# A two-layer decoder on eight cores: splitting slots, dense constants and last-layer queries put elsewhere in the order

## Chip, cores and metric

One Trainium2 chip, all 8 cores. The metric is the device time of the slowest core in microseconds (us). The input is a batch of 2 sequences of 512 tokens of width 1024; four cores share a sequence. In the first layer each of them computes all 512 rows of its sequence, in the last attention and behind it only its own 128 rows. No core talks to another.

## What is computed

Each of the two layers is attention, cross attention and feed-forward, with a residual add and a layer norm after each:

```python
x = layernorm(x + L0_attn(x))     # 32 heads of 32, rotary, causal; adds gated attention to 10 adapter rows
x = layernorm(x + L0_xattn(x))    # q = clip(round(x / s1 + z1), 0, 255); the same of the context; (q1 - z1) @ (q2 - z2) * s1 * s2
x = layernorm(x + L0_ffn(x))      # x @ W.T + b, and 4 active of 16 low-rank experts (r = 8), mixed by
                                  # softmax(log(prior + 1e-12) + x @ router_W.T + router_b)
x = layernorm(x + L1_attn(x))     # 32 query heads over one key/value head, ALiBi bias, causal
x = layernorm(x + L1_xattn(x))    # scores of x @ Wq + bq with ctx @ Wk + bk; mixes rows of the context
x = layernorm(x + L1_ffn(x))      # rows quantised to 8 bits, SwiGLU, quantised again
```

Most float32 products are done as three half-precision matmuls. Each operand is split into a half-precision value ("hi") and the half-precision rest ("lo"), and the product is hi·hi + hi·lo + lo·hi.

## The kernel before

The program has three stages, each closed by a barrier of all engines: the first attention (`stage_attention0`, to 307 us), the first layer's other parts (`stage_dense`, from 307 to 427 us) and the second layer (`stage_layer1`, from 427 us). Inside a stage every engine runs a list of instructions written out by hand. They wait for each other by semaphores, and an engine that waits holds up all that stands behind it on that engine. PE is TensorE, DVE VectorE, ACT ScalarE, POOL GpSimd and SP SyncE; SP issues most DMAs.

**First attention.** Time is a count of slots `s`; each engine has one loop over the slots, and tables say what it does in which. A group of four heads (`lg`) takes 16 slots, a round. In slots 0 to 15 the queries, keys and values of group 0 are projected (`project`, line 317; token tile i in slots 4i to 4i+3); from slot 16 on a head's scores are taken in each slot beside the projection of the next group. A finished tile is evacuated from PSUM by ACT (lines 486, 487) with the lo part of the values by DVE (line 76), rotated by POOL (lines 726 to 734), and turned by PE (line 344) in slots 10 (tiles 0 and 1) and 18 (tiles 2 and 3) of its group. ACT and DVE then split the turned block (`qk_hi` line 491, `qk_lo`), and scores wait for that: those of slots 16 to 19 for the first half, those from slot 20 on for the second.

Beside this ACT and DVE prepare other operands:
- `weights` (line 480): the hi parts of the next group's weights, in four portions. `W_FIRST` has the slots for group 1, whose four loads SP issues at the start; DVE makes the lo parts one slot later (`first_weights`), and POOL reloads a portion's buffer for group 2 three slots later.
- `piece(n, h)` (ACT line 502, DVE lines 627 and 629): half `h` of piece `n` of the context, quantised. `PREP_AT` gives the slots, DVE is one slot behind ACT. A piece is loaded by SP (`load_piece`, line 247) into one of two buffers; piece n+2 is loaded when piece n is done, and its issue stands `LOADS` = 4 slots behind the second half of piece n. The first piece needs the constants of the quantisation (DVE lines 652 to 657), made from four scalars in memory.

**Dense stage.** The tiles of the output projection, the quantised cross attention and the feed-forward follow each other in `SEQ`: proj 0, proj 1, proj 2, quant 0, proj 3, quant 1, ffn 0 and so on, numbered n. For each n PE multiplies, DVE adds the residual out of PSUM and normalises (lines 1132, 784 to 800, with POOL's power in line 811), and one or two places later PE turns the rows (`turn`, line 909), ACT evacuates them and DVE quantises or splits (`rows_turned`, lines 1095 and 1097). `MID[n]` names the rows that are turned between the halves of tile n, `END[n]` those behind it. PE starts tile n when DVE has emptied the banks of tile n-2. Two preparations for the feed-forward stand between the tiles: the splits of the experts' matrices `wx` and `bT` (`EXPERTS_AT` = 3: ACT lines 1013 and 1014, POOL lines 1154 and 1157) and `counts` (`COUNTS_AT` = 4: eleven small steps of DVE, lines 1065 to 1076, each waiting for the one ahead of it, with a logarithm by ACT, line 1010, after the first).

**Second layer.** PE makes the queries in eight groups of 16 float32 matmuls (line 1354), four groups to a PSUM bank. ACT writes the hi part of a bank (`qT_h`, line 1520), DVE the lo part. The scores read the queries stacked as hi, hi, lo over three times 32 partitions (`qS`), which DMAs copy there: SP the two hi parts (line 1325, 8 copies of 32 KB for each bank), POOL the lo part (line 1801, 4 copies). Between the banks stand rows of `w_xq` that ACT and DVE split for later use (`rows_hi`, `rows_lo`, lines 1512 and 76). SP loads 4 MB of `w_xq` ahead of these copies and 4 MB of `w_o1` between those of the two banks. The first score (line 1381) waits for all 12 copies of the first bank, and DVE's loop over the heads (line 1621) begins when its list has come to it.

Of the kernel before, what the change touches and what calls it, by code (L numbers as in the profile page):

```python
# [20 lines left out]
ALU = mybir.AluOpType  # L21
ACT = mybir.ActivationFunctionType
# [9 lines left out]
NH, HD = 32, 32  # L32
# [52 lines left out]
def stage_attention0(nc, m, d):  # L85
    with ExitStack() as ctx:
# [99 lines left out]
        W_FIRST, W_AT = (5, 9, 10, 11), (1, 5, 7, 10)  # L186
        LOADS = 4

        PIECES = 2 * KT
        AT_FIRST = 4  # L190
        PREP_AT = {(12, 13, 15, 18)[n]: ((n, 0), (n, 1)) for n in range(AT_FIRST)} | \
# [33 lines left out]
        with nc.Block() as block:  # L225
# [334 lines left out]
            def _(dve):  # L560
# [89 lines left out]
                dve.wait_ge(q_in, 16 * 4)  # L650
                for out, src in ((m.q1_inv, m.q1_scale), (m.q2_inv, m.q2_scale)):
                    dve.reciprocal(out[:, :], src[:, :]).then_inc(q_step, 1)
                for out, src in ((m.q1_off, m.q1_zp), (m.q2_off, m.q2_zp)):
                    dve.tensor_scalar(out[:, :], src[:, :], -1.0, 128.0, ALU.mult, ALU.add).then_inc(q_step, 1)
                dve.tensor_tensor(m.q_scale[:, :], m.q1_scale[:, :], m.q2_scale[:, :], ALU.mult).then_inc(q_step, 1)
                dve.wait_ge(q_step, 5)
                dve.scalar_tensor_tensor(out=m.q_off[:, :], in0=m.q1_off[:, :], scalar=float(C), in1=m.q2_off[:, :],
                                         op0=ALU.mult, op1=ALU.mult).then_inc(q_step, 1)
                for s in range(SLOTS):
# [31 lines left out]
                    if s - 1 in W_FIRST:  # L691
                        first_weights(1, W_FIRST.index(s - 1))
                    for part in PREP_AT.get(s - 1, ()):
                        piece(*part)
# [123 lines left out]
def stage_dense(nc, m, d):  # L818
    with ExitStack() as ctx:
# [30 lines left out]
        scaled = sem("scaled")  # L850
# [15 lines left out]
        COUNTS_AT, EXPERTS_AT = 4, 3  # L866
# [5 lines left out]
        with nc.Block() as block:  # L872
# [108 lines left out]
            def _(act):  # L981
# [25 lines left out]
                for n, (layer, t) in enumerate(SEQ):  # L1007
                    if n == COUNTS_AT:
                        act.wait_ge(set_step, 1)
                        act.activation(prior[:, :], prior[:, :], ACT.Ln).then_inc(ln_done, 1)  # L1010
                    if n == EXPERTS_AT:
                        act.wait_ge(operands, 16 * 3)
                        act.activation(wx_h[:, :, :], wx, ACT.Copy, scale=WS).then_inc(x_hi, 1)
                        act.activation(bT_h[:, :], bT, ACT.Copy, scale=WS).then_inc(x_hi, 1)
                    if layer == "ffn":
                        act.wait_ge(r_step, 5 * t + 2)
                        act.activation(e[:, :], logit[:, :], ACT.Exp, bias=nm[:, 0:1]).then_inc(r_exp, 1)  # L1017
                    if n in MID:
                        rows_turned(MID[n])
                    if layer == "ffn":  # L1020
                        act.wait_ge(z_turned, t + 1)
                        act.activation(zT_h[:, :], ZT[:, 0:P], ACT.Copy).then_inc(z_hi, 1)
                    if n in END:
                        rows_turned(END[n])
# [7 lines left out]
            def _(dve):  # L1032
# [70 lines left out]
                for n, (layer, t) in enumerate(SEQ):  # L1103
                    p = n % 2
                    if n == COUNTS_AT:
                        counts()
# [4 lines left out]
                    if layer == "ffn":  # L1111
                        router_lo(t)
                    if n in END:
                        rows_turned(END[n])
# [36 lines left out]
            def _(pool):  # L1151
                def scaled_lo(out, src, hi, done):

                    pool.tensor_scalar(src, src, WS, 0.0, ALU.mult, ALU.add).then_inc(scaled, 1)
                    scales[0] += 1
                    pool.wait_ge(scaled, scales[0])
                    pool.tensor_tensor(out, src, hi, ALU.subtract).then_inc(done, 1)

                scales = [0]
# [14 lines left out]
                for n in range(LAST + 1):  # L1174
                    if n == LAST:
                        rows_saved(*SEQ[n - 1])
                    ln.pool_root(pool, n)
                    if n:
                        if n == LAST:
                            rows_saved(*SEQ[n])  # L1180
                        else:
                            rows_saved(*SEQ[n - 1])
                    if n == EXPERTS_AT:
                        scaled_lo(bT_l[:, :], bT, bT_h[:, :], x_lo)
                    if n == EXPERTS_AT - 1:

                        pool.wait_ge(x_hi, 2)
                        scaled_lo(wx_l[:, :, :], wx, wx_h[:, :, :], x_lo)
# [5 lines left out]
def stage_layer1(nc, m, d, out):  # L1194
    with ExitStack() as ctx:
# [115 lines left out]
        with nc.Block() as block:  # L1311
            @block.sync
            def _(sp):
# [5 lines left out]
                for h in range(2):  # L1319
# [3 lines left out]
                    for j in range(G):  # L1323
                        for z in range(2):
                            sp.dma_start(qS[z * HD:(z + 1) * HD, j, fours(h), :], qT_h[j * HD:(j + 1) * HD, fours(h), :])\
                                .then_inc(q_stacked[h], 16)
# [178 lines left out]
            def _(act):  # L1505
# [11 lines left out]
                rows_hi(0, 2)  # L1517
                for h in range(2):
                    act.wait_ge(q_ready, h + 1)
                    act.activation(qT_h[:, fours(h), :], four(WO[h][:, :]), ACT.Copy, scale=QS).then_inc(kvq_hi, 1)  # L1520
                    if h == 0:
                        rows_hi(2, POOL_ROWS[0])
# [61 lines left out]
            def _(dve):  # L1584
# [21 lines left out]
                rows_lo(0, 2)  # L1606
                for h in range(2):
                    dve.wait_ge(kvq_hi, 3 + h)
                    split_lo(dve, qT_l[:, fours(h), :], four(WO[h][:, :]), QS, qT_h[:, fours(h), :]).then_inc(kvq_lo, 1)
                    if h == 0:  # L1610
                        rows_lo(2, POOL_ROWS[0])
# [327 lines left out]
```

## Time and profile before

| | |
|---|---|
| median of 3 runs | 601.55 us (599.99 to 607.91) |
| the profiled execution | 600.8 us |
| its span on the slowest core, core 5 | 599.0 us |
| spans of the other cores | 585.8 to 595.2 us |
| PE busy | 515.8 us, 86% of the span |
| DVE, ACT, POOL busy | 74%, 57%, 43% |
| granted TensorE clock, mean of core 5 | 0.945 |

The profiled execution's own time is 1.8 us above its span. The profile is read by stretches: in most of them PE is over 90% busy, and what an edit is worth is read where PE sits idle, from the time at which the next matmul starts and from what released it. The granted clock is a share of 2.4 GHz; 0.5 is the lower of its two levels, 1.2 GHz.

### The profile page before, as it was taken

How to read it: one execution, taken by the hardware profiler on the slowest of the kernel's cores; microseconds unless marked ns; L12 is line 12 of the kernel's file. 1: busy time of each engine (PE TensorE's matmuls, PEld its weight loads, DVE VectorE, ACT ScalarE, POOL GpSimd, SP SyncE). 2: the span in 40 equal slices, each digit the busy share in tenths (PEclk: the TensorE clock that was granted, in tenths of full speed). 3: DMA queues.
4: the chain of work that ended last, by engine and by line, in shares of the span. 5: the costliest groups of instructions: out<-in, count | busy, mean ns of one | idle time of the engine just before them, and what ended most of it. 6: DMA issues, size and time to landing. Idle time of an engine off the chain costs nothing. (4 is left out here: it accounts for less than half of the span.)

```text
span 599.0 us, 13159 instructions; the slowest of 8 cores (585.8 to 599.0 us)
## 1 busy us (share of the span) xinstructions
PE 515.8 (86%) x4798; PEld 313.1 (52%) x4798; DVE 444.6 (74%) x1122; ACT 339.9 (57%) x814; POOL 254.6 (43%) x324
## 2 busy tenths in 40 slices
PE   4566999999999999978989699989968797888972
PEld 1233556565656565633435355555856574884431
DVE  3558989898989898857556888786458795875665
ACT  4337979797979796766414212331249893756120
POOL 0347777778878773400001421213437660306200
PEclk9897999999999999975899999999989999889978
DMA  8644989899999678958603330000399902549400
GB/s 251 210 146 133 187 188 180 157 196 173 164 204 161 170 123 192 197 108 144 154 9 158 118 163 2 2 1 0 102 312 307 309 28 107 203 185 194 89 0 35
DMA packets 101552, 86.29 MB, mean 144 GB/s; under 512 B 90096, under 2 KB 91504, under 8 KB 99952
## 3 DMA queue, kind: packets, MB, share of 16 engines
q1 hardware_dynamic: 99024, 72.60, 50.3%
q0 software_dynamic: 2464, 12.85, 8.8%
q8 instruction: 38, 0.62, 0.4%
q14 instruction: 26, 0.21, 0.1%
HBM read 66.29 MB, written 0.52 MB: 112 GB/s over the span
## 5 line engine op out<-in xcount | busy, mean ns | idle before, releaser
L317 PE MATMUL bank<-wb_h,xT 128*128 128x384 f16 x512 | 147.6, 333 | 16.3 <-DVE wb_l L76 8.0
L530 ACT ACTIVATE a_probs<-bank,a_nmax 128x128 f16<-128x128 f32 (+3 forms) x128 | 68.7, 537 | 30.5 <-DVE a_nmax L572 30.1
L317 PE MATMUL bank<-wb_l,xT 128*128 128x384 f16 x256 | 85.2, 333 | 0.0
L572 DVE CUSTOM_DVE_ANT_0 bank<-bank,a_bias 128x128 f32<-128x128 f32 (+3 forms) x128 | 60.4, 510 | 23.7 <-PE bank L360 19.5
L317 PEld LDWEIGHTS bank<-wb_h,xT 128*128 128x128 f16 x512 | 50.4, 98 | 49.8 <-DVE wb_l L76 9.1
L531 ACT ACTIVATE bank<-bank,a_nmax 128x128 f32<-128x128 f32 (+3 forms) x128 | 65.6, 513 | 0.0
L76 DVE SCALAR_TENSOR_TENSOR a_probs<-bank,a_probs 128x128 f16<-128x128 f32 (+3 forms) x128 | 61.1, 481 | 0.3
L726 POOL TENSOR_TENSOR a_t<-a_qk,a_cos 128x256 f32<-128x256 f32 x32 | 25.8, 808 | 71.0 <-ACT a_qk L486 52.4
L292 PE MATMUL bank<-a_v_h,a_probsT 128*128 128x32 f16 x320 | 38.5, 181 | 5.4 <-DVE yT_l L76 5.4
L292 PEld LDWEIGHTS bank<-a_v_h,a_probsT 128*128 128x128 f16 x320 | 27.5, 97 | 27.6 <-issue 15.9
L811 POOL TENSOR_TENSOR de_rstd<-de_ve,de_half 128x1 f32<-128x1 f32 x12 | 6.6, 550 | 80.4 <-DVE de_ve L792 80.4
L708 POOL TENSOR_TENSOR wb_l<-x,wb_h 128x768 f16<-128x768 f32 x24 | 39.4, 1643 | 2.0
L897 PE MATMUL bank<-wb_h,xT 128*128 128x512 f16 x128 | 39.4, 379 | 0.0
L293 PE MATMUL bank<-a_v_l,a_probsT 128*128 128x32 f16 x320 | 37.2, 177 | 0.0
L294 PE MATMUL bank<-a_v_h,a_probsT 128*128 128x32 f16 x320 | 37.2, 177 | 0.0
L730 POOL TENSOR_TENSOR a_t<-a_qk,a_sin 128x128 f32<-128x128 f32 x64 | 33.5, 543 | 0.0
L480 ACT ACTIVATE wb_h<-x 128x768 f16<-128x768 f32 x32 | 27.1, 846 | 7.7 <-DMA x<-in_w_attn 7.7
L317 PEld LDWEIGHTS bank<-wb_l,xT 128*128 128x128 f16 x256 | 25.3, 99 | 9.6 <-issue 1.0
L531 ACT ACTIVATION_READ_ACCUMULATOR bank<-bank,a_nmax 128x1 f32 x128 | 28.3, 221 | 0.0
L293 PEld LDWEIGHTS bank<-a_v_l,a_probsT 128*128 128x128 f16 x320 | 27.4, 98 | 1.3
L1017 ACT ACTIVATE de_e<-de_logit,de_nm 128x16 f32<-128x16 f32 x4 | 1.2, 310 | 47.2 <-DVE de_nm L1039 47.2
L1806 POOL TENSOR_SCALAR l_bias<-rel,slopes 128x512 f32<-128x512 f32 x32 | 22.2, 703 | 12.4 <-DVE l_nmax L1621 12.2
(321 smaller groups left out, 1508.4 us busy)
## 6 DMA issues: line engine op xcount, KB each, us to landing
x<-in_w_attn POOLq DMA_DIRECT2D x24, 384.0 KB, 5.3
s<-in_w_q SPq DMA_DIRECT2D x1, 4096.0 KB, 15.1
l_s<-in_w_xq SPq DMA_DIRECT2D x4, 1024.0 KB, 11.1
l_s<-in_w_o SPq DMA_DIRECT2D x1, 4096.0 KB, 16.5
s<-in_w_xk SPq DMA_DIRECT2D x1, 4096.0 KB, 27.0
l_s<-in_ctxT SPq DMA_DIRECT2D x1, 4096.0 KB, 13.9
x<-in_w_attn SPq DMA_DIRECT2D x8, 384.0 KB, 8.9
l_s<-in_ctx_rows SPq DMA_DIRECT2D x1, 3072.0 KB, 9.6
```

The source lines that it names most:

```text
L76: return eng.scalar_tensor_tensor(out=out, in0=src, scalar=scale, in1=hi, op0=ALU.mult, op1=ALU.subtract)
L292: pe.matmul(out, lh, rh, start=start, stop=False)
L293: pe.matmul(out, lh, rl, start=False, stop=False)
L294: return pe.matmul(out, ll, rh, start=False, stop=stop)
L317: mm = pe.matmul(LIN[i % 2][:, 0:QKV], m.xT[:, i, k, int(p == 2), :], (w_l if p == 1 else w_h)[:, lg % 2, k, :], start=(n == 0), stop=(n = ...
L480: act.activation(w_h[:, lg % 2, at, :], w_st[:, at, :], ACT.Copy, scale=WS).then_inc(w_hi, 1)
L530: act.activation(probs[:, u % RING, 0:n], SC[u % 4][:, 0:n], ACT.Exp, bias=shift, scale=-1.0).then_inc(exp_hi, 1)
L531: act.activation(SC[u % 4][:, 0:n], SC[u % 4][:, 0:n], ACT.Exp, bias=shift, scale=-1.0, accum_out=tot[:, w % (2 * TT), 0, u % G:u % G + 1] ...
L572: dve.tensor_tensor_reduce(SC[u % 4][:, 0:n], SC[u % 4][:, 0:n], bias[:, T - n:T], -1.0, BIG, ALU.add, ALU.min, nmax[:, u % RING:u % RING ...
L708: pool.tensor_tensor(w_l[:, lg % 2, at, :], w_st[:, at, :], w_h[:, lg % 2, at, :], ALU.subtract).then_inc(w_lo, 1)
L730: pool.tensor_tensor(o2[:, :, :, z * h:(z + 1) * h], src[:, :, :, (1 - z) * h:(2 - z) * h], sn, ALU.mult).then_inc(rope_part, 1)
L897: mm = pe.matmul(bank(n, h)[:, :], lhs(k, int(z == 2)), (rhs_l if z == 1 else rhs_h)[:, k, halves(h)], start=(i == 0), stop=(last and i == ...
```

## The change

There are three parts.

1. First attention. The first portion of group 1's weights moves from slot 5 to slot 8 of ACT, behind the evacuation of tile 1. The constants of the quantisation move from ahead of DVE's loop into slot 10. Piece 2 moves from slot 15 to slots 18 and 19, piece 3 from slot 18 to slots 21 and 22, each half in a slot of its own; the loads of pieces 4 and 5 follow from slots 19 and 22 to 23 and 26.
2. Dense stage. `counts` and the splits of `wx` and `bT` move from tiles 4 and 3 into tile 2, between the two places at which rows are turned. The lo parts are made by DVE (one instruction each) instead of POOL (two each).
3. Second layer. The hi part of the first bank of queries is evacuated ahead of the rows of `w_xq`. Of its eight hi copies SP issues four and ACT the other four; `w_o1` is loaded behind SP's four. The rows 0 to 3 stand between the banks on ACT and on DVE.

```diff
-        W_FIRST, W_AT = (5, 9, 10, 11), (1, 5, 7, 10)
+        W_FIRST, W_AT = (8, 9, 10, 11), (1, 5, 7, 10)
+        QUANT_AT = 10
-        PREP_AT = {(12, 13, 15, 18)[n]: ((n, 0), (n, 1)) for n in range(AT_FIRST)} | \
+        PREP_AT = {12: ((0, 0), (0, 1)), 13: ((1, 0), (1, 1)), 18: ((2, 0),), 19: ((2, 1),), 21: ((3, 0),), 22: ((3, 1),)} | \
...
+                    if s == QUANT_AT:
+                        quant_constants()
...
-        COUNTS_AT, EXPERTS_AT = 4, 3
+        CONSTS_AT = 2
...
+                    if n == CONSTS_AT:
+                        act.wait_ge(operands, 16 * 3)
+                        act.activation(wx_h[:, :, :], wx, ACT.Copy, scale=WS).then_inc(x_hi, 1)
+                        act.activation(bT_h[:, :], bT, ACT.Copy, scale=WS).then_inc(x_hi, 1)
+                        act.wait_ge(set_step, 1)
+                        act.activation(prior[:, :], prior[:, :], ACT.Ln).then_inc(ln_done, 1)
...
+                    if n == CONSTS_AT:
+                        dve.wait_ge(x_hi, 1)
+                        split_lo(dve, wx_l[:, :, :], wx, WS, wx_h[:, :, :]).then_inc(x_lo, 1)
+                        dve.wait_ge(x_hi, 2)
+                        split_lo(dve, bT_l[:, :], bT, WS, bT_h[:, :]).then_inc(x_lo, 1)
+                        counts()
...
-                        for z in range(2):
+                        for z in range(1 + h):
...
-                rows_hi(0, 2)
                 for h in range(2):
                     act.wait_ge(q_ready, h + 1)
                     act.activation(qT_h[:, fours(h), :], four(WO[h][:, :]), ACT.Copy, scale=QS).then_inc(kvq_hi, 1)
                     if h == 0:
-                        rows_hi(2, POOL_ROWS[0])
+                        act.wait_ge(kvq_hi, 3)
+                        for j in range(G):
+                            act.dma_start(qS[HD:2 * HD, j, fours(0), :], qT_h[j * HD:(j + 1) * HD, fours(0), :])\
+                                .then_inc(q_stacked[0], 16)
+                        rows_hi(0, POOL_ROWS[0])
```

The order on ACT from slot 5 on, before, where `wb_h<-x` is a portion of weights, `a_qk` and `a_v_h` the evacuation of a tile, `a_qkT_h` the split of a turned block, `xo` and `xoT` pieces of the context:

```order
L480 ACTIVATE wb_h<-x 128x768
L486 ACTIVATE a_qk<-bank 128x256
L487 ACTIVATE a_v_h<-bank 128x128
L480 ACTIVATE wb_h<-x 128x768 x2
L491 ACTIVATE a_qkT_h<-bank 128x2x256
L480 ACTIVATE wb_h<-x 128x768
L486 ACTIVATE a_qk<-bank 128x256
L487 ACTIVATE a_v_h<-bank 128x128
L502 ACTIVATE xo<-xo,q_zp,q_inv 128x512 x2
L502 ACTIVATE xoT<-xoT,q_zp,q_inv 128x512 x2
L502 ACTIVATE xo<-xo,q_zp,q_inv 128x512 x2
L486 ACTIVATE a_qk<-bank 128x256
```

and in the changed kernel:

```order
L487 ACTIVATE a_qk<-bank 128x256
L488 ACTIVATE a_v_h<-bank 128x128
L481 ACTIVATE wb_h<-x 128x768 x3
L492 ACTIVATE a_qkT_h<-bank 128x2x256
L481 ACTIVATE wb_h<-x 128x768
L487 ACTIVATE a_qk<-bank 128x256
L488 ACTIVATE a_v_h<-bank 128x128
L503 ACTIVATE xo<-xo,q_zp,q_inv 128x512 x2
L503 ACTIVATE xoT<-xoT,q_zp,q_inv 128x512 x2
L487 ACTIVATE a_qk<-bank 128x256
L488 ACTIVATE a_v_h<-bank 128x128
L531 ACTIVATE a_probs<-bank,a_nmax 128x128
```

Tile 1 is now evacuated ahead of the first portion of weights, and tile 3 ahead of piece 2.

The order on DVE in the dense stage at tile 2, before, from the last operation of `rows_turned` for rows 1:

```order
L1097 TENSOR_SCALAR de_qaT<-de_clip 128x4x128
L1132 SCALAR_TENSOR_TENSOR de_sums<-bank,x 128x512 x2
L784 BN_STATS de_st<-de_sums 128x6 x2
L790 BN_AGGR de_mv<-de_st 128x2
L792 TENSOR_SCALAR de_ve<-de_mv 128x1
L800 TENSOR_SCALAR de_rows<-de_sums,de_mv,de_rstd 128x1024
L1118 TENSOR_SCALAR de_row<-bank,q_off 128x1
L1129 SCALAR_TENSOR_TENSOR de_sums<-bank,de_row,cols 128x512 x2
L1138 SCALAR_TENSOR_TENSOR de_sums<-de_sums,q_scale,x 128x512 x2
L784 BN_STATS de_st<-de_sums 128x6 x2
L790 BN_AGGR de_mv<-de_st 128x2
L792 TENSOR_SCALAR de_ve<-de_mv 128x1
```

and in the changed kernel, from the last operation of `rows_turned` for rows 0:

```order
L1100 TENSOR_SCALAR de_qaT<-de_clip 128x4x128
L76 SCALAR_TENSOR_TENSOR de_wx_l<-de_wx_st,de_wx_h 128x1152
L76 SCALAR_TENSOR_TENSOR de_bT_l<-de_bT,de_bT_h 128x1024
L1068 TENSOR_SCALAR de_prior<-de_prior 128x16
L1069 CAST de_af<-de_active 128x4
L1070 TENSOR_SCALAR de_af<-de_af 128x4
L1071 TENSOR_TENSOR de_af<-de_af 128x4
L1072 TENSOR_SCALAR de_cnt<-de_iota,de_af 128x16
L1074 SCALAR_TENSOR_TENSOR de_cnt<-de_iota,de_af,de_cnt 128x16 x3
L1076 TENSOR_SCALAR de_msk<-de_cnt 128x16
L1077 TENSOR_TENSOR de_msk<-de_msk,de_rb 128x16
L1079 TENSOR_TENSOR de_lp<-de_msk,de_prior 128x16
```

The splits and `counts` (lines 1068 to 1079 of the changed kernel) now stand ahead of the four operations that quantise rows 1 and ahead of the sum of tile 2.

The order on ACT at the start of the second layer, before, where `xT` and `l_s` are rows of `w_xq` and `l_qT_h` is the hi part of a bank of queries:

```order
L1516 ACTIVATE l_v_h<-bank 128x128
L1512 ACTIVATE xT<-l_s 128x1024 x2
L1520 ACTIVATE l_qT_h<-bank 128x512
L1512 ACTIVATE l_s<-l_s 128x1024 x2
L1520 ACTIVATE l_qT_h<-bank 128x512
```

and in the changed kernel:

```order
L1512 ACTIVATE l_qT_h<-bank 128x512
L1516 DMA l_qS<-l_qT_h 32x512 x4
L1505 ACTIVATE xT<-l_s 128x1024 x2
L1505 ACTIVATE l_s<-l_s 128x1024 x2
L1512 ACTIVATE l_qT_h<-bank 128x512
L1522 ACTIVATE l_probs,l_tot<-l_probs,l_nmax 128x512 x3
```

The first bank's evacuation is now ahead of all four rows, and four DMA issues are between them.

## Rows read from the trace of the kernel before

**Rows 1.** Timeline of PE, core 5, 17 to 62 us (start, us, what, idle before and releaser).
```profile
24.51 0.32 PE L317 MATMUL bank<-wb_h,xT 128*128 128x384 f16 x1 [4.18 <-issue]
...
48.79 1.12 PE L344 MATMUL bank<-ident,a_r 128*128 128x128 f32 x4 [6.65 <-POOL a_r L734]
...
51.76 0.61 PE L360 MATMUL bank<-a_qkT_h 32*128 32x512 f16 x2
```

**Rows 2.** Timeline of ACT, core 5, 17 to 75 us.
```profile
25.15 0.84 ACT L480 ACTIVATE wb_h<-x 128x768 f16<-128x768 f32 x1 [7.19 <-DMA x<-in_w_attn]
...
27.78 0.84 ACT L480 ACTIVATE wb_h<-x 128x768 f16<-128x768 f32 x1 [0.20 <-DMA x<-in_w_attn]
...
44.09 1.52 ACT L502 ACTIVATE xo<-xo,q_zp,q_inv 128x512 f32<-128x512 f32 x2 [8.82 <-DMA xo<-in_ctx_rows]
```

**Rows 3.** Timeline of DVE, core 5, 17 to 110 us.
```profile
23.61 0.23 DVE L652 RECIPROCAL q_inv<-q_scale 128x1 f32<-128x1 f32 x2 [3.68 <-DMA q_zp<-in_L_xattn_x_zp]
...
38.41 0.19 DVE L612 TENSOR_REDUCE a_akv<-bank 128x20 f32<-128x40 f32 x1
...
75.81 0.19 DVE L612 TENSOR_REDUCE a_akv<-bank 128x20 f32<-128x40 f32 x1
...
105.82 0.19 DVE L612 TENSOR_REDUCE a_akv<-bank 128x20 f32<-128x40 f32 x1
```

**Rows 4.** Window, core 5: us, busy of PE, PEld, DVE, ACT, POOL, granted clock, DMA share, GB/s.
```profile
24.00:28.00 4.00, 3.49 (x13) 1.75 (x14) 1.92 (x6) 2.35 (x5) 1.65 (x3) 0.63 0.84 247
```

**Rows 5.** Timeline of PE, core 0, 18 to 36 us.
```profile
23.83 0.48 PE L317 MATMUL bank<-wb_h,xT 128*128 128x384 f16 x1 [2.76 <-issue]
```

**Rows 6.** DMA issues of 36 to 37.5 us, core 5 (KB each, us to landing).
```profile
xo<-in_ctx_rows SPq DMA_DIRECT2D x1, 512.0 KB, 7.2
```

**Rows 7.** Timeline of PE, core 5, 318 to 400 us.
```profile
322.32 3.61 PE L939 MATMUL bank<-qb,de_qaT 128*128 128x512 bf16 x16
...
342.15 1.82 PE L909 MATMUL bank<-ident,de_rows 128*128 128x128 f32 x8 [4.99 <-DVE de_qaT L1097]
...
348.38 0.23 PE L929 MATMUL bank<-de_wx_h,xT 128*128 128x144 f16 x1
```

**Rows 8.** Timeline of ACT and DVE, core 5, 320 to 343 us.
```profile
323.22 1.16 ACT L1013 ACTIVATE de_wx_h<-de_wx_st 128x1152 f16<-128x1152 f32 x1
...
324.29 1.28 DVE L1132 SCALAR_TENSOR_TENSOR de_sums<-bank,x 128x512 f32<-128x512 f32 x2
...
336.68 2.08 DVE L1065 TENSOR_SCALAR de_prior<-de_prior 128x16 f32<-128x16 f32 x1
...
341.11 0.43 DVE L1095 TENSOR_SCALAR de_clip<-de_affine 128x512 f32<-128x512 f32 x1
```

**Rows 9.** DMA issues of 310.7 to 311 us, core 5.
```profile
de_bb<-in_L_ffn_b_base SPq DMA_DIRECT2D x1, 512.0 KB, 9.4
```

**Rows 10.** Timeline of PE, ACT, DVE and SP, core 5, 427 to 448 us.
```profile
427.83 14.46 PE L1354 MATMUL bank<-xoT,s 128*128 128x128 f32 x128
...
446.70 1.01 PE L1381 MATMUL bank<-l_kS,l_qS 96*128 96x512 f16 x2 [4.42 <-DMA l_qS<-l_qT_h]
...
436.68 0.58 ACT L1520 ACTIVATE l_qT_h<-bank 128x512 f16<-128x512 f32 x1
...
435.86 2.36 DVE L76 SCALAR_TENSOR_TENSOR xT<-l_s,xT 128x1024 f16<-128x1024 f32 x2 [6.35 <-ACT xT L1512]
...
447.47 0.69 DVE L1621 CUSTOM_DVE_ANT_0 l_probs<-bank,l_bias 128x512 f32<-128x512 f32 x1 [3.82 <-PE bank L1381]
...
437.29 5.45 SPq L1325 DMA_DIRECT2D l_qS<-l_qT_h  x8
```

**Rows 11.** DMA issues, core 5, of 442 to 443 us, then of 443 to 444.4 us.
```profile
l_qS<-l_qT_h SPq DMA_DIRECT2D x1, 32.0 KB, 5.0
...
l_qS<-l_qT_h SPq DMA_DIRECT2D x2, 32.0 KB, 15.5
...
l_qS<-l_qT_l POOLq DMA_DIRECT2D x1, 32.0 KB, 8.9
```

More of the change, by code:

```diff
@@ L648, in _, with quant_constants @@
                 dve.tensor_tensor(pre_p[:, :, 1, :], pre[:, :, :], pre_p[:, :, 0, :], ALU.subtract).then_inc(pre_done, 1)
[L650 to L658, printed above, removed]
+                def quant_constants():
+                    dve.wait_ge(q_in, 16 * 4)
+                    for out, src in ((m.q1_inv, m.q1_scale), (m.q2_inv, m.q2_scale)):
+                        dve.reciprocal(out[:, :], src[:, :]).then_inc(q_step, 1)
+                    for out, src in ((m.q1_off, m.q1_zp), (m.q2_off, m.q2_zp)):
+                        dve.tensor_scalar(out[:, :], src[:, :], -1.0, 128.0, ALU.mult, ALU.add).then_inc(q_step, 1)
+                    dve.tensor_tensor(m.q_scale[:, :], m.q1_scale[:, :], m.q2_scale[:, :], ALU.mult).then_inc(q_step, 1)
+                    dve.wait_ge(q_step, 5)
+                    dve.scalar_tensor_tensor(out=m.q_off[:, :], in0=m.q1_off[:, :], scalar=float(C), in1=m.q2_off[:, :],
+                                             op0=ALU.mult, op1=ALU.mult).then_inc(q_step, 1)
                 for s in range(SLOTS):
@@ L849, in stage_dense @@
         consts, operands, next_in, kv_in = sem("consts"), sem("operands"), sem("next_in"), sem("kv_in")
-        scaled = sem("scaled")
         x_hi, x_lo, set_step, ln_done = sem("x_hi"), sem("x_lo"), sem("set_step"), sem("ln_done")
@@ L1007, in _ @@
                 for n, (layer, t) in enumerate(SEQ):
[L1008 to L1014, printed above, removed]
                     if layer == "ffn":
@@ L1104, in _ @@
                     p = n % 2
-                    if n == COUNTS_AT:
-                        counts()
                     if layer == "ffn":
@@ L1151, in _ @@
             def _(pool):
[L1152 to L1159, printed above, removed]
                 ln.pool_setup(pool)
@@ L1182, in _ @@
                             rows_saved(*SEQ[n - 1])
[L1183 to L1188, printed above, removed]
 def stage_layer1(nc, m, d, out):
@@ L1605, in _ @@
                 split_lo(dve, v_l[:, :, :], values, 1.0, v_h[:, :, :]).then_inc(kvq_lo, 1)
-                rows_lo(0, 2)
                 for h in range(2):
@@ L1610, in _ @@
                     if h == 0:
-                        rows_lo(2, POOL_ROWS[0])
+                        rows_lo(0, POOL_ROWS[0])
                 for s in range(SLOTS):
```

## The prediction

> **What bounds the kernel now.** I read the page first: PE is busy for 86% of the span, so the gain is to be sought in PE's idle 14%. Then I asked the timeline of PE for the rows that have idle time before them, and the timelines of the engines that released them.
>
> In the first attention two idle stretches stand out: 4.18 us ahead of 24.51 and 6.65 us ahead of 48.79 [rows 1]. The first comes from DVE, which sat 3.68 us waiting for four scalars until 23.61, with the lo part of tile 0's values queued behind [rows 3]; the evacuation of tile 1 stood behind ACT's wait for the first weights, 7.19 us until 25.15 [rows 2]. The second comes from ACT's 8.82 us of waiting for piece 2 until 44.09 with tile 3's evacuation queued behind [rows 2]. Once the rounds run, one takes 30.0 us (75.81 to 105.82), while the first took 37.4 us (38.41 to 75.81) [rows 3].
>
> In the dense stage PE idles 4.99 us ahead of 342.15, released by DVE's quantised rows [rows 7]: `counts` held DVE from 336.68 to 341.11 [rows 8]. In the second layer the first score waits until 446.70, with 4.42 us idle, for the stacked queries [rows 10].
>
> **Part 1, first attention.** Nothing is added but a DVE instruction's place; each step is dated by what ends last.
> - Tile 1 is projected until 20.33 (4.18 us ahead of 24.51). DVE no longer waits, so PE goes on at once with tile 2, about 4.0 us at full clock, to 24.4.
> - The weights land as before: ACT splits the portions from 25.15, about 26.7 and 27.78, the last for 0.84 us [rows 2]. The turned block's split stands behind three portions now, and starts at 28.6. With 0.6 for ACT and 0.7 for DVE tile 3 of the projection starts at 29.9 instead of 32.06, so of 4.2 us removed 2.1 arrive. PE idles some 4 us ahead of it instead.
> - Pieces 0 and 1 and DVE's sum of line 612 follow 2.1 us earlier, at 36.3 instead of 38.41 [rows 3]. Piece 2 is loaded when piece 0 is done, 34.6 instead of 36.8, and lands 7.2 us later [rows 6], at 41.9.
> - Tile 3 ends at about 35 to 36.4 and is evacuated at once, since ACT isn't waiting for piece 2. POOL makes its prefix parts at 36.4, rotates tile 3 by about 40, and PE turns the block then instead of at 48.79 [rows 1].
> - Now piece 2 is late: its first half stands in slot 18 ahead of the block's split in slot 19. ACT works on it from 41.9 to 42.7; split 0.6 and 0.7 us: scores of slot 20 start at 44.1 instead of 51.76 [rows 1]. This is 7.6 us earlier.
> - Given back: piece 2's work on DVE (two halves of 1.1 us) ran while PE stood still, and half of it or all now falls into slots in which scores run. I take off 1.3 us of the 2.2.
>
> The sum is -6.3 us. Its bounds are -4.5 (all 2.2 given back, and PE at its lower clock once more behind the new wait) and -8.0. That clock is read in one window: behind the idle 4.18 us the granted clock was 0.63 over 24 to 28 us [rows 4].
>
> **Part 2, dense stage.** `bb`, the last of three loads for which ACT now waits in tile 2, is issued at 310.8 and lands 9.4 us later [rows 9], at 320.2. From there it is one chain: `wx_h` 1.16 us [rows 8] to 321.4; DVE's lo part of 1152 columns, by 1.18 us for 1024 (two in 2.36 us, [rows 10]) 1.3 us, to 322.7; that of `bT` 1.2, to 323.9; `counts`: ten of eleven steps took 2.35 us (338.76 to 341.11, [rows 8]), so 2.5, to 326.4; rows 1 quantised, four operations of 0.43 us [rows 8], to 328.1; first sum, half of 1.28 us, to 328.7.
> - PE ends quant 0 at 325.93 (322.32 and 3.61, [rows 7]) and needs the bank of that sum: a new idle of 2.8 us.
> - From 328.7 at full clock: a half of proj 3 5.2, rows turned 0.9, the other half 5.2, rows turned 0.9, quant 1 3.7: 344.6. Before it was 348.38 [rows 7].
> - DVE must have quantised rows 2 by the second turning at 340: before, its work from the sum of tile 2 at 324.29 to `counts` at 336.68 took 12.4 us [rows 8], of which about 2 were operations stretched beside POOL's splits. So it is 328.1 and 10.4, 338.5, with four operations 340.2. It fits.
> - An idle of 2.76 us on core 0 [rows 5] was followed by matmuls of 0.32 us where 0.16 is the spacing at full clock. I charge the 1.75 us that some 3.5 us at half speed cost.
>
> The gain is 3.8 less 1.75, so -2.0 us. Bounds: -3.8 if the clock stays up, 0 if `bb` lands 2 us later.
>
> The Trainium skill speaks against this part: "Perfetto Trace Analysis", section "Optimizing Scalar/DVE Operations", says that with a saturated DVE work is better moved to ScalarE or even GpSimd, and here 2.5 us go the other way. The rows show what POOL's help costs: the first step of `counts` took 2.08 us beside POOL's split [rows 8], where its neighbours take 0.2. By the rule I would add 2.5 us to the sum, by the row nothing, as the chain above has them already.
>
> **Part 3, second layer.** 64 of 128 matmuls are done at 427.83 + 7.23 = 435.1, where ACT evacuated at 436.68 behind its wait for `w_xq` [rows 10]. Now it does so at 435.1, to 435.7.
> - SP took 5.45 us for 8 copies, 0.68 each [rows 10]. Four from 435.7 end at 438.4, the last begins at 437.7 and lands 5.0 us later [rows 11], at 442.7. ACT's own price isn't shown. Lower bound: nothing; upper: three times SP's, 2 us each, which no row excludes, and ACT's rows start 5 us later. I take SP's, the nearest row.
> - POOL's four begin at 436.7, 1.6 us earlier. 443.7 is when the last lands.
> - DVE: its rows 0 to 3 (1.18 us each [rows 10]) stand ahead of the second bank. ACT begins its rows at 438.2; DVE follows with 439.3 to 444.0 and 0.7 for the bank: 444.7. Then its loop may start. Before it started at 447.47 [rows 10]. So DVE's list is what is late next, and the gain is 2.7 us; behind `bias` of POOL, whose copies of the second bank start 1 us later, nothing waits before the fifth head.
>
> I take -2.5. Bounds: -2.7 and +1, since `w_o1` is now issued at 438.4 instead of 442.7, beside the last copies of POOL and ACT. The two copies of SP behind `w_o1` took 15.5 us to land, POOL's first one 8.9 [rows 11]; with 8.9 for the last at 438.2 the score starts at 447.1.
>
> On this the Trainium skill ("DMA: Bandwidth & Descriptors", section "Issuing engines are not separate DMA queues") says that issuing from several engines saves only the time of issuing. By that rule the copies gain the 2.7 us of four issues and share engines with `w_o1`; the trace agrees so far as POOL's own queue did not spare its copy 8.9 us.
>
> **The sum.** -6.3 - 2.0 - 2.5 = -10.8 us of the profiled 600.8 us: 590.0. The median stands 0.75 above it, so 601.55 - 10.8 gives 590.8 us.
>
> **The rivals.**
> - Copies held up (chance 0.17). `w_o1` delays the last copies of POOL or ACT to the 447.1 above. For it speaks the 8.9 us, against it that SP's copy 0.7 us ahead of `w_o1` took 5.0. Part 3 is then 0 and the time 593.3 us.
> - The first round gives more back (0.14). DVE's pieces 2 and 3 fall between scores and weights wait in the same list: the first round stays near 33.5 us where I expect some 32. Part 1 is -4.5 and the time 592.6; with the rival above 595.
> - All parts near their upper ends (0.17): -8.0, -3.8, -2.7, or 587.1 us. For it speaks that DVE and ACT had idle time in the first round, and that the operations stretched beside POOL get shorter.
> - Slower (0.03): ACT issues a copy in 2 us instead of 0.68, so its last begins at 441.7, 3.3 us behind `w_o1`, and lands after the 15.5 us seen there, at 457.2. The first score is then 10.5 us later than before, against 8.3 gained by the other parts: 603.8 us. It decides from a landing at 455.0 on.
> - The forecast itself has 0.49, its own range is 588.5 to 593.
>
> **How the numbers follow.** The range takes the forecast, the upper ends, and the two rivals of 592.6 and 595 with a little for a late `bb` (up to 2 us): 586.5 to 596.5 us. Faster by over 2%, about what a measurement of this kernel can tell from no change, begins at 589.5 us: all of the third rival and 0.2 of the forecast's 0.49, 0.37. Slower by over 2% needs 613.6 us, beyond the fourth rival: 0.01. The rest, 0.62, is within 2%.
>
> **What would show it.** Right: DVE no longer waits for the scalars; ACT's wait for piece 2 is there but ends by 42 with tile 3 evacuated by 37; scores of slot 20 at 44; a new idle of PE of 3 us ahead of proj 3 and none ahead of 342; the first score of the second layer 2 to 3 us earlier against the stage's start, released by DVE's list. Wrong: a first round of 35 us or more; `counts` waiting longer than 3 us for `bb`; copies from ACT's queue that take over 8 us.

## The result

The changed kernel took 594.67 us (median of 4 runs, 591.78 to 595.8), the kernel before 601.02 us beside it. The ratio is 0.990, 95% interval [0.986, 0.993]: 6.3 us less, no change by the bound of 2%. The forecast was 590.8, so 4.5 of the 10.8 us expected did not arrive. Some executions run slower, most of them with one die's cores at a lower granted clock; the ratios leave them out, the medians do not.

Where they went is read by stretches. The slowest core differs from run to run, so the table has the median of the eight cores of the profiled execution and their span, in us. The first round goes from the first to the second evaluation of the sum of DVE's line 612 (613 in the changed kernel), the second round to the third one. The dense stage goes from its first matmul to the first query matmul of the second layer, the last two columns from there to the first and to the last matmul of the scores.

| | first round | second round | dense stage | first score | last score | spans of the cores |
|---|---|---|---|---|---|---|
| before | 36.4 (34.9 to 39.2) | 30.0 on all | 120.5 (120.4 to 121.6) | 18.3 (16.2 to 18.9) | 63.5 (60.3 to 65.8) | 585.8 to 599.0 |
| after | 31.6 (30.1 to 35.1) | 34.2 (30.0 to 36.0) | 117.9 (114.7 to 121.1) | 19.0 (17.4 to 20.5) | 65.2 (61.9 to 66.6) | 578.1 to 594.0 |

Part 1 gave what was expected up to the end of the first round, and the next round took most of it back. Part 2 gave between nothing and 5.8 us, by the core. Part 3 gave nothing.

### The profile page after: what moved, and what is told of

It is laid out like the page before. It is cut to its first block and busy times, and to the rows that moved or that the text cites. A ratio compares the mean times of both kernels' runs of the same rounds, so it can differ in the third digit from the quotient of the medians.

```text
span 594.0 us, 13157 instructions; the slowest of 8 cores (578.1 to 594.0 us)
## 1 busy us (share of the span) xinstructions
PE 517.2 (87%) x4798; PEld 314.7 (53%) x4798; DVE 442.8 (75%) x1124; ACT 339.7 (57%) x814; POOL 245.0 (41%) x320
## 5 line engine op out<-in xcount | busy, mean ns | idle before, releaser
L318 PE MATMUL bank<-wb_h,xT 128*128 128x384 f16 x512 | 151.3, 341 | 12.5 <-DVE wb_l L76 10.6
L318 PE MATMUL bank<-wb_l,xT 128*128 128x384 f16 x256 | 87.2, 341 | 0.0
L293 PEld LDWEIGHTS bank<-a_v_h,a_probsT 128*128 128x128 f16 x320 | 27.4, 97 | 30.5 <-issue 14.7
L361 PE MATMUL bank<-a_qkT_h 32*128 32x128 f16 (+3 forms) x128 | 20.1, 311 | 9.8 <-DVE a_qkT_l L76 7.4
```

The costliest lines, as they stand in the source:

```text
L293: pe.matmul(out, lh, rh, start=start, stop=False)
L318: mm = pe.matmul(LIN[i % 2][:, 0:QKV], m.xT[:, i, k, int(p == 2), :], (w_l if p == 1 else w_h)[:, lg % 2, k, :], start=(n == 0), stop=(n = ...
```

## The profile after

**First attention.** Timeline of PE, core 5 (answers to [rows 1]):

```profile
29.92 0.34 PE L318 MATMUL bank<-wb_h,xT 128*128 128x384 f16 x1 [2.80 <-DVE a_qkT_l L76]
...
43.91 0.39 PE L361 MATMUL bank<-a_qkT_h 32*128 32x512 f16 x2 [2.39 <-DVE a_qkT_l L76]
...
70.18 0.21 PE L293 MATMUL bank<-a_v_h,a_probsT 128*128 128x32 f16 x1 [2.05 <-DMA a_probsT<-a_probs]
```

Timeline of ACT, core 5 (to [rows 2]), and of DVE (to [rows 3]):

```profile
34.83 0.38 ACT L487 ACTIVATE a_qk<-bank 128x256 f32<-128x256 f32 x1 [1.24 <-PE bank L318]
...
41.83 0.81 ACT L503 ACTIVATE xo<-xo,q_zp,q_inv 128x512 f32<-128x512 f32 x1 [3.02 <-DMA xo<-in_ctx_rows]
```

```profile
27.36 0.22 DVE L654 RECIPROCAL q_inv<-q_scale 128x1 f32<-128x1 f32 x2
...
36.27 0.19 DVE L613 TENSOR_REDUCE a_akv<-bank 128x20 f32<-128x40 f32 x1
...
68.32 0.19 DVE L613 TENSOR_REDUCE a_akv<-bank 128x20 f32<-128x40 f32 x1
...
102.86 0.19 DVE L613 TENSOR_REDUCE a_akv<-bank 128x20 f32<-128x40 f32 x1
```

The first three rows of PE and ACT are the forecast's, to 0.2 us: tile 3 at 29.9, its evacuation ahead of piece 2, scores of slot 20 at 43.9. DVE waits for no scalar. Then comes what the forecast has nowhere: the second round lasts 34.5 us, and in it PE waits for a transpose of probabilities (line 293). SP and POOL show what is new just before. Timeline of SP, core 5, where SPq rows are issues:

```profile
52.23 0.57 SPq L248 DMA_DIRECT2D xo<-in_ctx_rows  x1
52.85 5.31 SPq L241 DMA_TRANSPOSE a_probsT<-a_probs  x3
58.21 0.56 SPq L248 DMA_DIRECT2D xoT<-in_ctx_rows  x1
```

and the timeline of POOL, then the DMA issues of 60 to 64 us:

```profile
59.93 1.14 POOL L721 DMA_DIRECT2D x<-in_w_attn  x2
66.30 0.59 POOL L721 DMA_DIRECT2D x<-in_w_attn  x1
```

```profile
x<-in_w_attn POOLq DMA_DIRECT2D x2, 384.0 KB, 8.2
a_probsT<-a_probs SPq DMA_TRANSPOSE x4, 10.4
```

Piece 5 (512 KB) is issued 1.7 us ahead of two reloads of weights (384 KB each). In the kernel before it was issued at 56.45 and the reloads at 67.43 and 68.03, 11 us apart. There the transposes ahead of the reloads (64 to 66 us) took 3.1 to 3.3 us and the two behind them 7.5 and 6.7, for which PE did not wait; DMA issues of 68.3 to 70 us in the kernel before:

```profile
a_probsT<-a_probs SPq DMA_TRANSPOSE x2, 7.1
```

In the changed kernel the three behind the reloads take 10.0 to 10.8 us. PE's idle time of 2.05 us is less than half of the 4.5 us by which the round is longer. Behind it comes the lower clock, 0.50 over 72 to 76 us, where the kernel before has 1.00 from 68 to 92 us (columns as in [rows 4]):

```profile
72.00:76.00 4.00, 4.00 (x33) 2.02 (x32) 1.60 (x4) 2.73 (x9) 3.52 (x6) 0.50 1.15 266
```

The cores are not alike in this. On core 2 piece 5 is issued 1.4 us ahead of the reloads too, but the transposes behind them take 6.7 to 8.0 us and the round 30.0. What makes the same order cheap on that core is not shown.

**Dense stage.** Timeline of ACT, core 5 (to [rows 8]), and of PE (to [rows 7]):

```profile
315.20 1.16 ACT L1022 ACTIVATE de_wx_h<-de_wx_st 128x1152 f16<-128x1152 f32 x1 [3.52 <-DMA de_bb<-in_L_ffn_b_base]
```

```profile
323.67 1.03 PE L901 MATMUL bank<-s,yT_h 128*128 128x512 f16 x2 [3.33 <-DVE de_sums L1139]
...
342.18 0.23 PE L933 MATMUL bank<-de_wx_h,xT 128*128 128x144 f16 x1
```

The window of core 5 behind that idle time (columns as in [rows 4]):

```profile
324.00:328.00 4.00, 4.00 (x11) 1.45 (x10) 3.23 (x8) 0.66 (x1) 0.55 (x1) 0.50 0.00 0
328.00:332.00 4.00, 4.00 (x19) 1.92 (x18) 3.82 (x8) 0.40 (x1) 0.03 (x1) 0.84 0.00 0
```

On core 7 the same ACT instruction has no wait, and feed-forward tile 0 begins 34.2 us behind the stage's start instead of 40.35:

```profile
308.68 1.16 ACT L1022 ACTIVATE de_wx_h<-de_wx_st 128x1152 f16<-128x1152 f32 x1
```

**Second layer.** Timelines of PE, ACT and SP of core 5 (to [rows 10]):

```profile
441.55 0.70 PE L1374 MATMUL bank<-l_kS,l_qS 96*128 96x512 f16 x2 [4.43 <-DMA l_qS<-l_qT_h]
```

```profile
430.01 0.60 ACT L1512 ACTIVATE l_qT_h<-bank 128x512 f16<-128x512 f32 x1 [6.71 <-PE bank L1347]
430.63 3.21 ACTq L1516 DMA_DIRECT2D l_qS<-l_qT_h  x4
433.89 2.00 ACT L1505 ACTIVATE xT<-l_s 128x1024 f16<-128x1024 f32 x2 [3.29 <-issue]
```

```profile
422.50 1.99 SPq L1310 DMA_DIRECT2D l_s<-in_w_xq  x4
430.63 3.07 SPq L1318 DMA_DIRECT2D l_qS<-l_qT_h  x4
433.74 0.90 SPq L1308 DMA_DIRECT2D l_s<-in_w_o  x1
```

and the DMA issues of 432.6 to 433.3 us (to [rows 11]):

```profile
l_qS<-l_qT_l POOLq DMA_DIRECT2D x3, 32.0 KB, 7.1
l_qS<-l_qT_h SPq DMA_DIRECT2D x2, 32.0 KB, 7.6
l_qS<-l_qT_h ACTq DMA_DIRECT2D x2, 32.0 KB, 8.1
```

The last copies are issued 10.5 us behind the layer's start (433.2 less 422.66), where SP's last one was at 13.8 us (441.65 less 427.83). But each takes 6.5 to 8.3 us to land where SP's took 3.7 to 5.1, from all three queues alike. PE is released by the same kind of copy, after the same 4.4 us of idle time.

The last of the four loads of `w_xq` was issued at 423.82. DMA issues of 423.8 to 424.6 us:

```profile
l_s<-in_w_xq SPq DMA_DIRECT2D x1, 1024.0 KB, 15.1
```

So it lands 16.3 us behind the layer's start, and the last copy 2.5 us after it, at 18.8. In the kernel before these were 16.5 and 18.8 us. On every core of both kernels the last copy lands 1.4 to 3.0 us after that load, however early it was issued.

## The experiments

The ratios to the kernel before with their 95% intervals stand in a table behind the edits; stretches are medians of the cores as above, from one profiled execution of each kernel.

**The parts alone.** Three kernels, each the kernel before with one of the three parts of the diff.

> The kernel before with part 1 alone. Theory A (the moved loads of pieces 4 and 5 now meet the reloads of weights, and the transposes of probabilities queue behind both): first round near 32 us on core 5's kind of core, second round 32 to 36 us instead of 30.0 on most cores, with PE waiting 2 to 4 us for a transpose that takes about 10 us to land; the sum gains 2 to 4 us, a time 2 to 4 us under the kernel before. Rival B (the long second round in the changed kernel came from something else than part 1, or from chance): second round 30.0 us on all cores, gain 6 us.

> The kernel before with part 2 alone. Theory A (what part 2 gives on a core hangs on when bb lands, because ACT's wait for three loads includes it): cores on which bb lands within 6.6 us of its issue go from the stage's start to feed-forward tile 0 in 34.2 us instead of 40.9, the others, where ACT waits 2 us or more, in 36 to 40.6 us; the time of the slowest core falls by 0.3 to 4 us. Rival B (the cost is DVE's splits beside the chain, not bb): all cores gain the same, about 2 us.

> The kernel before with part 3 alone. Theory A (the copies are issued earlier but land no earlier, as they stand among 4 MB of w_xq and 4 MB of w_o1): every copy of the first bank takes 6.5 to 9 us to land instead of 4 to 5, first score 17.5 to 20 us behind the stage's start as before, and a time within 1 us of the kernel before. Rival B (the forecast's chain): first score 2.5 us sooner against the stage's start, time 2.5 us less.

Part 1: first round 31.9 us, second 35.1 (33.2 to 37.4), and 0.6% saved, near 3.4 us: theory A. Part 2: dense stage 115.5 us, with cores from 114.7 to 120.6, so the gain differs by core as A has it, 0.5%. Part 3: first score at 19.2 us against 18.3, its copies of 9.3 us (SP, ACT) and 6.6 us (POOL) on core 5; ratio 1.003, theory A. The ratios of the three add up to 0.8% saved where the whole has 1.0%.

**The loads' slots in the kernel before.**

```diff
+        LOAD_AT = {{19: 23, 22: 26}.get(s, s): n for s, n in LOAD_AT.items()}
```

> The kernel before with one edit: pieces 4 and 5 are loaded in slots 23 and 26 instead of 19 and 22, as in the changed kernel; all else as before. If the slots of these two loads alone make the collision, the second round is 32 to 37 us on most cores instead of 30.0, with PE waiting for a transpose, the first stays at 37 us, and the time is 2 to 5 us above the kernel before. If the collision needs part 1's other moves as well (the earlier pieces, DVE's order), the second round stays at 30.0 us and the time is the same.

The second round takes 35.0 us (31.5 to 37.4), the first 35.8, and the kernel is slower: 1.010 [1.006, 1.014], which is 6 us and a little more than the 2 to 5 expected. So the two loads alone make the collision, with DVE, ACT and pieces 2 and 3 where they were. Core 3, timeline of PE, and its DMA issues of 67 to 71 us:

```profile
80.26 0.21 PE L293 MATMUL bank<-a_v_h,a_probsT 128*128 128x32 f16 x1 [5.42 <-DMA a_probsT<-a_probs]
```

```profile
x<-in_w_attn POOLq DMA_DIRECT2D x2, 384.0 KB, 11.0
a_probsT<-a_probs SPq DMA_TRANSPOSE x3, 13.5
```

**The loads two slots sooner in the changed kernel.**

```diff
+        LOAD_AT = {{23: 21, 26: 24}.get(s, s): n for s, n in LOAD_AT.items()}
```

> The changed kernel with the loads of pieces 4 and 5 issued two slots sooner, in slots 21 and 24, so that they are 5 us or more ahead of the two reloads of weights. Theory A (collision of the loads): transposes issued in the 8 us behind slot 26 land in 3 to 6 us again, PE does not wait for them, the second round is 30 to 31 us on all cores, and the time is 2 to 4 us under that of the changed kernel. Rival B (the reloads of weights alone, or other cores' traffic, delay the transposes): second round stays 32 to 36 us on most cores, no gain.

The second round is 30.0 us on seven cores and 31.5 on the eighth. On core 1 piece 5 is issued at 51.65 and the reloads at 56.90; the DMA issues of 57 to 61 us:

```profile
x<-in_w_attn POOLq DMA_DIRECT2D x2, 384.0 KB, 5.8
a_probsT<-a_probs SPq DMA_TRANSPOSE x3, 6.5
```

The ratio is 0.984, 3.6 us better than the changed kernel's by these ratios. So the reloads alone do not make the long round; it takes the loads of pieces close ahead of them.

**ACT doesn't wait for bb.**

```diff
-                sp.dma_start(bb[:, :], d["L0_ffn_b_base"].partition_broadcast(P)).then_inc(operands, 16)
+                sp.dma_start(bb[:, :], d["L0_ffn_b_base"].partition_broadcast(P)).then_inc(bb_in, 16)
...
-                        act.wait_ge(operands, 16 * 3)
+                        act.wait_ge(operands, 16 * 2)
...
-                        pool.wait_ge(operands, 16 * 3)
+                        pool.wait_ge(bb_in, 16)
```

> The changed kernel, but ACT waits in tile 2 of the dense stage for wx and bT alone; bb has a semaphore of its own, on which only POOL waits. Theory A (bb's landing decides what part 2 gives): ACT waits 1 us at most, PE has no idle ahead of proj 3, and all eight cores go from the stage's start to feed-forward tile 0 in 34.2 to 36 us, where the changed kernel has 34.2 to 40.6; its time falls by 1 to 5 us. Rival B (wx and bT are as late as bb, by a DMA system that is busy with kvw too): cores with 38 us and more remain, no gain.

The dense stage is 114.7 us on seven cores and 117.2 on one, core 6. There `bT` itself landed 9.6 us after its issue:

```profile
317.71 1.16 ACT L1023 ACTIVATE de_wx_h<-de_wx_st 128x1152 f16<-128x1152 f32 x1 [2.57 <-DMA de_bT<-in_lora_bT]
```

So what was said of the stage holds on seven cores, and on the eighth rival B does in part: the other two loads can be late too. What was said of the time did not: 0.989, as the changed kernel. The second round was still 34.7 us (up to 38.8), and the slowest core, 1, had 34.0 there and its last score only 69.7 us into the layer. That the mend of one stage does not show because others draw the slowest core is the likely reading; the next kernel bears on it.

**Both mends.**

> The changed kernel with both mends: pieces 4 and 5 loaded in slots 21 and 24, and bb on a semaphore of its own. If the two causes are separate and both right, the second round is 30 to 31 us and the dense stretch 34.2 to 36 us on nearly all cores, and the time is 3 to 8 us under the changed kernel, 586 to 591 us. If one covers the other on the slowest core, it is no better than the mend of the loads alone.

Second round 30.0 us (up to 30.5), dense stage 114.7 (up to 116.5), ratio 0.977. That is within what was expected; against the mend of the loads alone (0.984) the intervals overlap.

**Part 3 undone, both mends kept.**

> Both mends, with part 3 undone (the second layer as in the kernel before). If part 3 is worth nothing or a little less, as its run alone showed (from the stage's start to the last score 61.8 to 66.3 us), this stretch is 60 to 65 us and the time within 1.5 us of the kernel with both mends. If part 3 gains its forecast 2.5 us once the rest is mended, this kernel is 2 to 3 us slower than that.

0.979 against 0.977: part 3 is worth nothing that can be told. In the profiled execution core 2 was the slowest, with a dense stage of 121.3 us: `bT` landed 10.1 us after its issue and ACT waited 4.14 us for it. So with `bb` apart the stage can still be as long as before.

**What holds the copies.** First w_o1 behind the copies of both banks:

```diff
                 for h in range(2):
-                    if h:
-                        load(s2, "w_o1")
...
+                load(s2, "w_o1")
                 sp.dma_start(bq[:, :], d["bq"]).then_inc(b_in, 16)
```

> The changed kernel, but w_o1 is loaded behind the copies of both banks. Theory A (w_o1, issued 0.5 us behind the last copies, delays their landing, as the rival 'copies held up' of the prediction has it): the last copies of the first bank land in 5 us or less, the first score comes 16 to 17 us behind the stage's start instead of 17.4 to 20.5. Theory B (the copies wait behind w_xq, which is in flight when they are issued at 8 us): the copies still take 6.5 us or more, the first score 17.5 us or more behind the start, time as the changed kernel within 1 us.

Mixed: copies still take 6.3 to 7.8 us on core 5, as theory B has it, but the first score is at 17.0 us (15.9 to 18.2), 2 us sooner, as A has it. The last score is no sooner, 64.9: on core 6 PE waited 5.79 us at the first output projection until 459.48, and w_o1, issued at 441.32, took 18.1 us to land. The copies of the second bank, which now have w_o1 behind them and not ahead, landed in 1.7 to 2.3 us on all cores, where they took 7.2 to 14.2 in the changed kernel. Then the other load:

```diff
-                for n in range(4):
+                def load_xq(n):
                     sp.dma_start(s3[:, 2 * n:2 * n + 2, :], d["w_xq"][:, 2 * n:2 * n + 2, :]).then_inc(w_in[f"w_xq{n}"], 16)
+                for n in range(2):
+                    load_xq(n)
...
                     if h:
+                        for n in range(2, 4):
+                            load_xq(n)
                         load(s2, "w_o1")
```

> The changed kernel, but the second 2 MB of w_xq are loaded behind the copies of the first bank, ahead of w_o1. Theory B (the copies wait behind w_xq): w_xq's first half has landed by the time of the copies, they land in 3 to 4.5 us, and the first score comes 15.5 to 17 us behind the stage's start; DVE's list is then what is late, and the time is 1 to 3 us under the changed kernel. Theory A (what is issued behind the copies delays them): 2 MB are then issued behind them as w_o1 was, copies take 6.5 us or more, no gain.

Theory B, and more than it said. The copies of 430.2 to 431.7 us, core 5:

```profile
l_qS<-l_qT_h ACTq DMA_DIRECT2D x3, 32.0 KB, 2.1
l_qS<-l_qT_h SPq DMA_DIRECT2D x3, 32.0 KB, 2.3
l_qS<-l_qT_l POOLq DMA_DIRECT2D x3, 32.0 KB, 2.1
```

The first score comes at 14.4 us, as soon as PE has made the queries. The last comes at 62.1 us, 3.1 us sooner where the first is 4.6 us sooner, because w_o1 is late again: on core 5 it lands at 456.9 (433.07 and 23.8), where PE ends 3.50 us of idle time. The time was not better (0.990); the second round was not mended in this kernel.

**The order of the loads on the mended kernel.** With w_o1 between the banks and the second half of w_xq behind both:

> Both mends, and part 3 with another order of loads: the first 2 MB of w_xq, the copies of the first bank, w_o1, the copies of the second bank, then the other 2 MB of w_xq. If the copies wait behind w_xq, the first score comes 14.3 to 16 us behind the stage's start instead of 17 to 20.5; w_o1 lands earlier than in the run with w_xq ahead of it, so that PE doesn't wait at the first output projection, and from the stage's start to the last score it takes 59 to 62 us instead of 61 to 69; time 2 to 5 us under the kernel with both mends, 584 to 588 us. If w_o1 behind the copies is what holds them, first score at 17 us or later and no gain.

First score at 14.6 us as expected, but the last at 68.3 us instead of 63.2, and the ratio is 0.983 beside 0.977 (the intervals overlap). ACT's list has a row of w_xq among the heads. Timeline of ACT, core 5:

```profile
446.01 1.06 ACT L1511 ACTIVATE l_s<-l_s 128x1024 f16<-128x1024 f32 x1 [7.29 <-DMA l_s<-in_w_xq]
```

My expectation had overlooked this row; the next kernel takes the due times of all loads from the timelines: 1 MB of w_xq, then w_o1, behind the first bank's copies, the last 1 MB behind the second's.

> Both mends, and part 3 with a third order of loads: the first 2 MB of w_xq, the copies of the first bank, 1 MB of w_xq, w_o1, the copies of the second bank, the last 1 MB of w_xq. ACT takes row 4 of w_xq 27 us behind the stage's start and row 6 at 45 us (read in the changed kernel), so neither load should be late now; w_o1 should land some 30 to 33 us behind the start, as in the changed kernel. If so, the first score comes at 14.3 to 16 us, the stretch from the stage's start to the last score takes 59 to 62 us (63.2 is the median of the cores with both mends), and the time is 1 to 3 us under the kernel with both mends, 585 to 589 us. If PE waits 3 us or more for w_o1 or a row of w_xq again, the stretch is 63 us or more and nothing is gained: then earlier copies only move the wait.

The first score is at 14.3 us, the last at 60.7 (60.2 to 61.7). Timeline of PE, core 6: the queries end and the scores begin without a gap, and what PE waits for next is DVE's list, 3.3 us.

```profile
432.76 0.72 PE L1353 MATMUL bank<-xoT,s 128*128 128x128 f32 x5
433.32 0.60 PE L1380 MATMUL bank<-l_kS,l_qS 96*128 96x512 f16 x2
437.21 0.39 PE L1380 MATMUL bank<-l_kS,l_qS 96*128 96x512 f16 x1 [3.30 <-DVE l_nmax L1622]
```

| kernel | median, us | ratio to before, 95% interval |
|---|---|---|
| part 1 alone | 598.93 | 0.994 [0.990, 0.999] |
| part 2 alone | 600.6 | 0.995 [0.990, 0.999] |
| part 3 alone | 603.47 | 1.003 [0.999, 1.008] |
| before, loads late | 609.44 | 1.010 [1.006, 1.014] |
| changed, loads early | 591.94 | 0.984 [0.977, 0.990] |
| changed, bb apart | 596.51 | 0.989 [0.983, 0.994] |
| both mends | 589.68 | 0.977 [0.972, 0.982] |
| both mends, part 3 undone | 588.54 | 0.979 [0.973, 0.984] |
| changed, w_o1 last | 597.31 | 0.989 [0.982, 0.995] |
| changed, w_xq's half late | 598.46 | 0.990 [0.984, 0.995] |
| both mends, w_xq's half last | 592.04 | 0.983 [0.978, 0.988] |
| both mends, w_xq in three steps | 584.1 | 0.971 [0.966, 0.975] |

The kernel before stood at 602.6 to 603.4 us in these comparisons, so the ratios are compared, not the medians. The last kernel is faster than both kernels of this document: 581.64 to 585.73 us. Its interval overlaps that of both mends, but its slowest execution is below their fastest (586.21).

## Why the prediction was right or wrong

**Part 1, -6.3 us forecast, 3.4 found alone.** The dates named up to slot 20 (29.9, 36.3, 41.9 and 44.1) were met within 0.2 us on core 5. The first round began 2.1 us sooner there and was 5.4 shorter (37.4 to 32.05), so it ended 7.5 us sooner, at 68.32 for 75.81; in the median of the cores it was 6.4. So the 1.3 us taken off for piece 2's work on DVE were too much on core 5. The step that failed is the assumption that a round once running takes 30.0 us whatever the change. The loads of pieces 4 and 5 had gone from slots 19 and 22 to 23 and 26 with no price put on it. Their new neighbours are POOL's reloads of weights, and the transposes behind these took 10.0 to 10.8 us on core 5 instead of 6.7 and 7.5. The round cost 4.2 us more in the median of the cores, 4.5 on core 5, where 2.05 us are PE's wait and most of the rest is the lower clock behind it. That the loads do it alone was shown from both sides, by the kernel before with late loads and by the changed kernel with early ones. The rival "the first round gives more back" came nearer in size (-4.5), but its place, the first round, was wrong.

**Part 2, -2.0 us forecast.** The chain behind `bb` was right: from its landing to the sum that PE waits for 8.5 us were forecast, and 315.2 to 323.67 is 8.5. Its size hung on one landing, 9.4 us on the core read. It was 6.1 to 10.2 us over the cores, and where it was 6.1 to 6.4 (three cores) ACT waited 0.2 us at most, PE not at all, and 5.8 us were gained. So the upper bound of -3.8 was too small: it took `bb` at 320.2 as given. In the median of the cores the stage was 2.6 us shorter. On core 5 DVE waited 3.31 us behind `bb`, more than the 3 us that the prediction had named as a sign against it. The price of the clock, 1.75 us, was too small as well. Core 5 began feed-forward tile 0 6.1 us later than core 7; 3.3 of these are the idle time, which leaves 2.8 us for the stretch at granted 0.50 and then 0.84. That ACT need not wait for `bb` at all was not seen: only POOL reads it.

The forecast weighed a rule of the Trainium skill ("Perfetto Trace Analysis", section "Optimizing Scalar/DVE Operations"), by which it may make sense to move some work off a saturated DVE, and would have added 2.5 us by it. The runs side with the row: with DVE making both splits and no wait for `bb`, the stage took 114.7 us instead of 120.5. No run moved the splits to DVE without moving `counts` too, so what the splits alone are worth is not shown.

**Part 3, -2.5 us forecast, nothing found.** The evacuation came 7.35 us behind the layer's start (7.3 forecast), the issues took 3.1 us on SP (2.7) and 3.2 on ACT, 0.80 each (0.68). The step that failed is the landing, "the last begins at 437.7 and lands 5.0 us later": it was 8.3 us, and the first score came at 18.9 instead of 15.9. The prediction had named a landing over 8 us as a sign against it, and had the rival "copies held up" with part 3 at 0. That rival had the outcome and blamed w_o1, which the runs give about 2 us. The larger cause is w_xq: when the copies were issued 8 us into the layer, its last two loads of 1 MB each were still in flight, and landed at 11.3 and 16.3 us (core 5). The forecast's 5.0 us had been read from a copy issued 13.8 us into the layer, when there was less of it left. With the two loads out of the way ten of the twelve copies landed in 1.8 to 2.4 us on that core and the last two in 3.6 and 3.8. The forecast also misread the issue of the copy it took the 5.0 us from: it was at 441.65, 1.1 us ahead of w_o1 and not 0.7.

On the issuing queues the Trainium skill ("DMA: Bandwidth & Descriptors", section "Issuing engines are not separate DMA queues") says that DMAs from all engines share the same 16 DMA engines, so that a second issuer saves its issue time only. The trace agrees: the copies of three queues took 7.1, 7.6 and 8.1 us at the same time.

**The time.** Of the 6.3 us measured the medians of the cores give about 5: 4.3 at the end of the second round (6.4 at the end of the first, 2.1 of it lost again), 2.6 in the dense stage, and the last score of the second layer 1.7 us later. How the rest divides is not settled, as the time is the slowest core's and not the median's. The time lies inside the forecast's range of 586.5 to 596.5 us, but in part by luck: the range reached so far up for a first round that gives back more, for copies held up and for a late `bb`, and the largest loss, the second round, was in neither the sum nor a rival.

## What to carry to other kernels

List the DMAs that an edit moves, with the bytes of each, and look at what is issued within some microseconds of the new place, by every queue and in later rounds too: in these runs small transfers on the critical path paid for large ones ahead of them. Before an early issue is counted as a gain, read what is in flight at that time, and order large loads by the time at which each is first needed, read from the engines' own lists. Make a wait name only what the waiting instruction reads, and expect a mend to show only when it reaches the slowest core.

## What the runs showed that was not expected

- Most copies of 32 KB landed 1.8 to 2.4 us after their issue where the large loads ahead of them had landed, the last 8.8 us into the layer (core 5, w_xq's half late), in 6.5 to 8.3 us with the last 2 MB of w_xq still in flight (core 5, changed kernel), and in 12.5 us (median of SP, second bank, changed kernel) behind w_o1. Transposes of probabilities took 3.1 us with no large load just ahead of them (core 3, before with loads late, issued at 63.48) and 13.2 to 14.5 us behind piece and reloads (same core, 66.71 to 69.96).
- An idle time of PE of 2.03 us in the dense stage (core 0) was followed by a granted clock of 1.00 over 324 to 332 us, and one of 3.33 us (core 5) by 0.50 over 324 to 328 us.
- The same program differs from core to core in what it waits for: one landing of 6.1 or 10.2 us made the dense stage 114.7 or 120.8 us long.
